# A decoder kernel: Mamba convolutions split between TensorE and VectorE, and constant products between the first score products of its 16-head attentions

## What was changed

In the attentions TensorE makes, behind each of the six `scores` that run ahead (p < 0), two (masked) or one (unmasked) product of the identity with 256 columns of x into `out_bank`, which `values` later overwrites.

In L1_attn the stream and the two convolution blocks become one block. Chunk 0 (`first`) is convolved by TensorE: for d = 0 the four taps are multiplied into the columns of in_proj (`folded`, VectorE, from a new packed parameter of 512 columns), so that four accumulated products of shifted x give the convolution at once; for d = 1 four diagonal matrices (`turned_taps`, ScalarE) are multiplied with shifted `u[0]`. Bias and Silu are one ScalarE instruction per half. Chunk 1 (`last`) is convolved by VectorE as before. TensorE's order: plain products of chunk 1, folded taps, gate products, turned taps. ScalarE's: turned_taps, half_guard, skip, Silus of d = 0, gates, select, Silus of d = 1. GpSimd clears buffers, then centres out_proj.

```diff
--- before.py
+++ after.py
@@ -795,6 +795,9 @@
             for p in range(-LEAD, NP + 3):
                 if p + LEAD < NP:
                     scores(p + LEAD)
+                if p < 0:
+                    for _ in range(2 if masked else 1):
+                        nc.tensor.matmul(out_bank[:, 0:S], K.w("ident"), K.x[:, 0:S], start=True, stop=True)
                 if 0 <= p < NP:
                     shifted(p)
                 if p % 2 == 0 and 0 <= p // 2 + 1 < NQ:
@@ -1233,63 +1236,109 @@
             middle = [sb(f"middle{d}", [2 * D_STATE, T], prep, BF16) for d in range(2)]
             ones = sb("ones", [P, S], prep)
             skip = sb("skip", [P, 2, DC, P], prep)
-            jobs = []
...
+            folded, turned_taps = (sb(n, [P, D_CONV, P], prep) for n in ("folded", "turned_taps"))
+            with ExitStack() as inner:
+                sem = Sems(nc, inner, "L1_attn_conv")
+                own, folded_ready, taps_ready = sem("dve_own"), sem("folded_ready"), sem("taps_ready")
+                plain_done, conv_done, gate_done = sem("plain_done"), sem("conv_done"), sem("gate_done")
+                convolved, u_done = sem("convolved"), sem("u_done")
+                tap_banks, plain_banks, gate_banks = K.bank[2:4], K.bank[0:2], K.bank[4:8]
+                block = inner.enter_context(nc.Block())
+                first, last = 0, 1
+                half = lambda h: slice(h * HALF, (h + 1) * HALF)
+                by_two = lambda ap: ap.rearrange("p (b s) -> p b s", b=2)
+
+                @block.tensor
+                def _(pe):
+                    def taps(weight, src):
+                        for h in range(2):
+                            for back in range(D_CONV):
+                                done = nc.tensor.matmul(by_two(tap_banks[h][:])[:, :, back:], weight[:, D_CONV - 1 - back],
+                                                        by_two(src[:, half(h)])[:, :, 0:S - back], start=(back == 0),
+                                                        stop=(back == D_CONV - 1), skip_group_check=True)
+                            done.then_inc(conv_done, 1)
+
+                    for h in range(2):
+                        nc.tensor.matmul(plain_banks[h][:], W("in_proj")[:, last * P:(last + 1) * P], x[:, half(h)],
+                                         start=True, stop=True).then_inc(plain_done, 1)
+                    pe.wait_ge(folded_ready, 1)
+                    taps(folded, x)
+                    for c in range(DC):
+                        for h in range(2):
+                            nc.tensor.matmul(gate_banks[2 * c + h][:], W("in_proj")[:, (DC + c) * P:(DC + c + 1) * P],
+                                             x[:, half(h)], start=True, stop=True).then_inc(gate_done, 1)
+                    pe.wait_ge(u_done, 2)
+                    pe.wait_ge(taps_ready, D_CONV)
+                    taps(turned_taps, u[0][:, first])
+
+                @block.scalar
+                def _(act):
+                    for j in range(D_CONV):
+                        nc.scalar.activation(turned_taps[:, j], ident, ACT.Copy, scale=W("conv_w1")[:, j:j + 1]
+                                             ).then_inc(taps_ready, 1)
+                    nc.scalar.activation(half_guard[:], K.w("guard"), ACT.Copy, scale=0.5)
+                    for side in range(2):
                         for c in range(DC):
...
+                            nc.scalar.activation(skip[:, side, c], ident, ACT.Copy, scale=W(f"D{side}")[:, c:c + 1])
+
+                    def from_taps(d):
+                        for h in range(2):
+                            act.wait_ge(conv_done, 2 * d + h + 1)
+                            nc.scalar.activation(u[d][:, first, half(h)], tap_banks[h][:], ACT.Silu,
+                                                 bias=W(f"conv_b{d}")[:, first:first + 1]).then_inc(u_done, 1)
+
+                    def from_vector(d):
+                        act.wait_ge(convolved, d + 1)
+                        nc.scalar.activation(u[d][:, last], conv[:, last], ACT.Silu).then_inc(u_done, 1)
+
+                    from_taps(0)
+                    from_vector(0)
+                    for c in range(DC):
+                        for h in range(2):
+                            act.wait_ge(gate_done, 2 * c + h + 1)
+                            nc.scalar.activation(gate[:, c, half(h)], gate_banks[2 * c + h][:], ACT.Silu)
+                    nc.scalar.activation(select[:], W("every32").unsqueeze(2).to_broadcast([P, 2 * D_STATE, P]), ACT.Copy)
+                    from_taps(1)
+                    from_vector(1)
+
+                @block.vector
+                def _(dve):
+                    chain = Chain(dve, own)
+                    for j in range(D_CONV):
+                        done = nc.vector.tensor_tensor(folded[:, j], W("in_proj")[:, first * P:(first + 1) * P],
+                                                       W("conv_rows")[:, j * P:(j + 1) * P], ALU.mult)
+                    done.then_inc(folded_ready, 1)
+                    for h in range(2):
+                        dve.wait_ge(plain_done, h + 1)
+                        done = nc.vector.tensor_copy(xin[:, last, half(h)], plain_banks[h][:])
+                    chain.link(done)
+                    for d in range(2):
+                        src = (xin, u[0])[d][:, last]
+                        if d == 1:
+                            dve.wait_ge(u_done, 3)
+                        tap = lambda j: W(f"conv_w{d}")[:, last * D_CONV + j:last * D_CONV + j + 1]
+                        cv, sv = batches(conv[:, last]), batches(src)
+                        chain.link(nc.vector.tensor_scalar(conv[:, last], src, tap(D_CONV - 1),
+                                                           W(f"conv_b{d}")[:, last:last + 1], ALU.mult, ALU.add))
+                        for back in range(1, D_CONV):
+                            done = nc.vector.scalar_tensor_tensor(
+                                out=cv[:, :, back:], in0=sv[:, :, 0:S - back], scalar=tap(D_CONV - 1 - back),
+                                in1=cv[:, :, back:], op0=ALU.mult, op1=ALU.add)
+                            if back < D_CONV - 1:
+                                chain.link(done)
+                        done.then_inc(convolved, 1)
+
+                @block.gpsimd
+                def _(pool):
+                    chain = Chain(pool, sem("pool_own"))
+                    chain.link(nc.gpsimd.memset(ones[:], 1.0))
+                    for part in (rows[0], rows[1], mirrored):
+                        chain.link(nc.gpsimd.memset(part[96:, :], 0.0))
+                    centre_out_proj(pool, W("out_proj"))
+
+                @block.sync
+                def _(sp):
+                    K.fetch_next(sp)
             stream(K, "L1_attn_xproj", [
                 copy_job(K, ("act", "dve")[h], DT_RANK + 2 * D_STATE, HALF,
                          [(W(f"x_proj{d}")[:, c * 40:(c + 1) * 40], u[d][:, c, h * HALF:(h + 1) * HALF])
@@ -2559,6 +2608,8 @@
         n = lambda name: i["L1_attn_" + name]
         p[f"L1_attn.conv_w{d}"] = chunks(n(f"conv_{b}w").reshape(-1, D_CONV))
         p[f"L1_attn.conv_b{d}"] = chunks(n(f"conv_{b}b")[:, None])
+        if d == 0:
+            p["L1_attn.conv_rows"] = np.broadcast_to(n("conv_w").reshape(-1, D_CONV)[:P].T.reshape(1, -1), (P, D_CONV * P))
 
         p[f"L1_attn.x_proj{d}"] = chunks(np.roll(n(f"x_proj_{b}w").T, -DT_RANK, 1))
         dt_proj = n(f"dt_proj_{b}w").T
```

More of the change, by code:

```diff
@@ L1235, in L1_attn @@
             skip = sb("skip", [P, 2, DC, P], prep)
-            jobs = []
-            for m in range(2 * DC):
-                for h in range(2):
-                    pairs = [(W("in_proj")[:, m * P:(m + 1) * P], halves(x)[h])]
-                    dst = (xin if m < DC else gate)[:, m % DC, h * HALF:(h + 1) * HALF]
-                    if m < DC:
-                        jobs.append(copy_job(K, "dve", P, HALF, pairs, dst))
-                    else:
-                        jobs.append(("act", P, [(0, HALF, pairs)],
-                                     lambda bank, dst=dst: nc.scalar.activation(dst, bank[:], ACT.Silu)))
@@ L1246, in L1_attn @@
-            stream(K, "L1_attn_in", jobs, on_sync=K.fetch_next, on_pool=lambda pool: centre_out_proj(pool, W("out_proj")))
-            for d in range(2):
-                src = xin if d == 0 else u[0]
-                with ExitStack() as inner:
-                    sem = Sems(nc, inner, f"L1_attn_conv{d}")
-                    own, convolved = sem("dve_own"), sem("convolved")
-                    block = inner.enter_context(nc.Block())
-                    @block.vector
-                    def _(dve):
-                        chain = Chain(dve, own)
-                        taps = W(f"conv_w{d}")
-                        for c in range(DC):
-                            tap = lambda j: taps[:, c * D_CONV + j:c * D_CONV + j + 1]
-                            cv, sv = batches(conv[:, c]), batches(src[:, c])
```

(29 more changed lines are left out.)

## The program it belongs to

```python
# L1_attn: Mamba with two directions, D_INNER = 256, D_CONV = 4
xr = x @ in_proj_w.T
xf, res = jnp.split(xr, [D_INNER], axis=-1)
xf = silu(causal_dw_conv(xf, conv_w, conv_b))         # per channel, 4 taps back in time
y = ssm(xf, res, x_proj_w, dt_proj_w, ...)            # gated by silu(res)
xb = silu(causal_dw_conv(xf, conv_b_w, conv_b_b))     # a second convolution, of the first one's result
y_b = ssm(xb, res, ..., reverse=True)
return (y + y_b) @ out_proj_w.T
# L1_xattn, L2_xattn (with an added mask or bias), L3_attn, L3_xattn (without): 16 heads of depth 8
softmax(q k^T + mask) v
```

## The kernel as it stood

| | us |
|---|---|
| median of 3 runs | 1574.84 (1573.39 to 1580.92) |
| profiled execution | 1576.1 |
| its span | 1574.3, granted clock 0.894 on average |
| TensorE, VectorE, ScalarE, GpSimd busy | 1212.7, 983.2, 885.3, 555.6 |

### One profiled run, no edit

How to read it: one execution, slowest core, us unless ns; L and a number is a source line. 1 busy time by engine, 2 the same in 40 slices (tenths; PEclk the granted TensorE clock), 3 DMA queues, 4 the chain that set the end, 5 groups by cost and what they waited for, 6 DMA issues and landing times. The chain is left out here.

```text
span 1574.3 us, 21154 instructions
## 1 busy us (share of the span) xinstructions
PE 1212.7 (77%) x6990; PEld 609.5 (39%) x6990; DVE 983.2 (62%) x1986; ACT 885.3 (56%) x1825; POOL 555.6 (35%) x681
## 2 busy tenths in 40 slices
PE   8999647166666676987656998968968988979886
PEld 3575422022222233542212653433443434724552
DVE  3673455999999936732667645545537558628752
ACT  3674143599999935874224874144724745624643
POOL 1462014488888844100224114011102223504430
PEclk9999886599999987999878999986986999999998
DMA  4000000000000015101005300025015110000000
GB/s 150 2 2 1 22 9 0 1 0 0 1 0 0 0 51 154 32 19 56 0 0 185 64 2 18 0 58 115 1 56 139 23 56 1 2 1 0 1 1 13
DMA packets 44108, 48.75 MB, mean 31 GB/s; under 512 B 3808, under 2 KB 40800, under 8 KB 42848
## 3 DMA queue, kind: packets, MB, share of 16 engines
q1 hardware_dynamic: 40688, 45.83, 10.1%
q10 hardware_dynamic: 3312, 1.57, 0.3%
HBM read 34.28 MB, written 13.11 MB: 30 GB/s over the span
## 5 line engine op out<-in xcount | busy, mean ns | idle before, releaser
L1548 POOL TENSOR_TENSOR L_attn_z<-L_attn_state,L_attn_r 128x1024 f32<-128x1024 f32 x64 | 151.0, 2360 | 21.6 <-DVE L_attn_state L1534 14.8
L1534 DVE TENSOR_TENSOR_SCAN L_attn_state<-bank,L_attn_w 128x512 f32<-128x512 f32 x128 | 149.0, 1205 | 0.0
L1445 PE MATMUL bank<-L_attn_z,const 128*128 128x512 f32 x256 | 139.4, 673 | 0.2 <-POOL L_attn_z L1552 0.2
L950 DVE CUSTOM_DVE_ANT_0 L_xattn_core_logits<-bank,L_xattn_mask 128x256 f32<-128x256 f32 x256 | 98.6, 422 | 45.7 <-PE bank L722 33.5
L1429 PE MATMUL bank<-L_attn_rows,L_attn_select 128*128 128x512 bf16 x96 | 36.3, 435 | 79.6 <-ACT L_attn_C L1497 42.9
L1485 ACT ACTIVATE L_attn_r<-L_attn_after_dt,L_attn_half_guard,L_attn_A 128x512 f32<-128x512 f32 x128 | 96.5, 802 | 0.0
L1475 ACT ACTIVATE bank<-L_attn_dt,L_attn_A 128x510 f32<-128x510 f32 x128 | 86.4, 675 | 12.9 <-DVE L_attn_state L1534 12.9
L862 ACT ACTIVATE L_xattn_core_probs<-bank 128x512 f32<-128x512 f32 x132 | 71.6, 596 | 36.3 <-PE bank L765 24.9
L1552 POOL TENSOR_TENSOR L_attn_z<-L_attn_z,L_attn_C 128x1024 f32<-128x1024 f32 x32 | 75.8, 2370 | 23.3 <-ACT L_attn_C L1497 23.3
L1515 DVE TENSOR_TENSOR L_attn_w<-bank,L_attn_udt 128x1024 f32<-128x1024 f32 x64 | 78.2, 1222 | 5.3 <-PE bank L1429 1.6
L722 PE MATMUL bank<-L_xattn_core_rows 48*128 48x256 bf16 x384 | 61.0, 303 | 18.0 <-DVE L_xattn_core_top L950 11.6
(11 more groups left out here) (506 smaller groups left out, 3062.0 us busy)
## 6 DMA issues: line engine op xcount, KB each, us to landing
L_xattn_core_rows<-L_xattn_core_slots SPq DMA_DIRECT2D x48, 96.0 KB, 2.3
L_xattn_core_rows<-L_xattn_core_slots SPq DMA_DIRECT2D x12, 384.0 KB, 5.6
weights<-in_pack_L_ffn SPq DMA_DIRECT2D x2, 2118.5 KB, 8.4
L_xattn_core_slots<-L_xattn_core_k_parts SPq DMA_DIRECT2D x24, 128.0 KB, 2.1
weights<-in_pack_L_ffn SPq DMA_DIRECT2D x1, 2824.0 KB, 11.0
L_xattn_core_slots<-L_xattn_core_q_parts SPq DMA_DIRECT2D x9, 192.0 KB, 2.2
weights<-in_pack_L_xattn SPq DMA_DIRECT2D x1, 1539.5 KB, 7.0
weights<-in_pack_L_attn SPq DMA_DIRECT2D x2, 768.0 KB, 8.5
```

The source lines that it names most:

```text
L950: last = nc.vector.tensor_tensor_reduce(logits[:, c], scores_bank[side][:, c * S:(c + 1) * S], mask[:, 2 * b + c, :], 1.0, MASKED, ALU.add ...
L1445: last = nc.tensor.matmul(y_bank[2 * c + half][:], ident, z[:, g % NS, c], start=False, stop=False, skip_group_check=True)
L1534: nc.vector.tensor_tensor_scan(state[:, g % NS, c, ::step], a_bank[c][:, ::step], w[:, g % 2, c, ::step], 0.0, ALU.mult, ALU.add).then_inc ...
L1548: nc.gpsimd.tensor_tensor(z[:, g % NS], state[:, g % NS], r[:, g % NS], ALU.mult).then_inc(z_done, 1)
```

## A guess before measuring

No engine bounds the whole; each stage has its own limit. Mamba -9.6 and constant products -4.3 sum to -13.9 us: 1562.2 from the profiled 1576.1, 1560.9 from the median 1574.84; forecast 1561, range 1554 to 1568.

## Timing with the edit

The edit saved 1.4% of the run time.

The changed kernel takes 1554.3 us, the median of four runs (1553.19 to 1560.62), beside 1576.84 for four of the kernel before; the ratio is 0.9864, 95% interval 0.9835 to 0.9892. By the two ratios it is 17 to 21 us faster. The profiled execution, the slowest of the four, took 1560.62; its span is 15.5 us shorter than that of the earlier trace rows.

What follows compares the result with a forecast made beforehand.

Steps and rivals of the forecast that it cites:

- Block, -8.7: Merged convolution block: TensorE's 22 products set the end, next start 235.9 for 244.59, 8.7 us gained, range 7.0 to 9.2.
- Rival (d): Merged block: half its gain goes to a misjudged order, selection copy or second chain; 1565 to 1569 us, chance 0.11.
- x_proj, -1.3: Products behind the merged block: all at full clock, 7.10 for 8.41 us, 1.3 gained, 0 if the clock still falls.
- all of them should run as in the first window: x_proj products: TensorE idles about 2 us, not 22, before them, so they run at full clock, 7.10 us.
- dt_proj, +0.4: 8-row products behind x_proj: same clock fall, other moment, 0.4 us lost; no fall saves about 3.6, at once costs 3.4.
- L1_xattn -1.2, L2_xattn -0.9: Masked attentions' starts: constant products raise the clock afterwards, saving 1.2 and 0.9 us; bounds 2.7 gained, 0.7 lost.
- L3_attn, 0: L3_attn's start: the wait for rows landing absorbs what is gained ahead of it; 0, bounds plus or minus 1 us.
- the fixed transfer: L3_attn: the rows' transfer hangs on SP's own queue, not TensorE, so the 2.57 us wait absorbs gains; 0.
- L3_xattn, -2.2: L3_xattn's start at 2.4 GHz: 4 x 0.2, 1.5 and 1.3 saved, 3.6 in all; 2.2 taken, bounds 0 and 3.6.
- pairs without value products are thin, so it may sink once in between: L3_xattn's pairs ahead: the clock may sink once, so 2.2 us is taken instead of 3.6.
- rival (b): Clock holds through dt_proj and all attention starts: -22.6 us at most, 1552; with half, some 1556; chance 0.15.
- Rival (c): Merged block itself runs at 1.2 GHz, each product costing 0.86 us more; all 22 give 1590 us; chance 0.04.

Runs made afterwards that it cites:

- e1: Changed kernel without the constant products, so the convolutions alone; 1572.21 us, ratio 0.9953 to the kernel before.
- e2: Kernel before with the constant products alone added; 1570.6 us, ratio 0.9949 to the kernel before.
- e4: Changed kernel with ScalarE's Silu of VectorE's second chunk placed between the two Silus of the turned taps; 1559.77 us, ratio 0.989 to the kernel before.
- e6: Changed kernel with eight more constant products ahead of batch 2's scores in L3_attn, where TensorE waits for rows; 1560.77 us, ratio 0.9885 to the kernel before.
- e7: Changed kernel with one constant product instead of two behind each pair ahead in the masked attentions; 1568.7 us, ratio 0.9943 to the kernel before.
- e9: The repeat: the changed kernel run once more, unedited; 1561.07 us, ratio 0.9893 to the kernel before.
- e3: Changed kernel with constant products of 8 rows instead of 128, same number, place and duration; 1565.36 us, ratio 0.9927 to the kernel before.
- e5: Changed kernel with dt_proj products 128 rows high instead of 8, the added weight rows zero; 1554.05 us, ratio 0.9849 to the kernel before.
- e8: Changed kernel with the edits of e4, e5 and e6 together; 1550.04 us, ratio 0.9808 to the kernel before.
- e10: Changed kernel with three more constant products in the masked attentions, at TensorE's wait for GpSimd's shifts; 1560.54 us, ratio 0.9887 to the kernel before.
- e11: Changed kernel with the edits of e8 and e10 together; 1550.13 us, ratio 0.982 to the kernel before.

## Looking back

### Why the prediction held, and where it was off

The forecast was 1561.0, the range 1554 to 1568. The median of 1554.3 is just inside the range, the repeat's 1561.07 on the forecast. That second match is in part luck: the forecast was 13.9 us below 1574.84, and the repeat's neighbours of before took 1579.62. As a gain, 13.9 was too little: the ratios give 17 to 21 us, the two halves in sum 15.5, the two spans 15.5. And it is that near because two misses cancel in part. The convolutions with x_proj and dt_proj were put at -9.6 and brought -7.4 by e1's ratio (-6.6 in the spans); the constant products were put at -4.3 and brought -8.1 by e2's ratio (-8.9 in the spans). By its steps:

- **Block, -8.7.** Measured -8.79. TensorE is the bound, ScalarE's tail is behind it, VectorE's chains are 4.7 to 5.3 us with 2.43 between them, the folds (0.90 us for all four, for a bound of 1.7) and the centring are hidden. Rival (d) did not come: the selection copy ran beside the turned taps. Of the tail, 0.94 us was in the order of the Silus (e4).
- **x_proj, -1.3.** Measured +0.3, outside the bound of 0: the clock fell in it again (0.81). The step "all of them should run as in the first window" failed here and in e1, e6, e7 and e9 (8.73 each), and held in e3, e4, e5, e8, e10 and e11 (7.03). e3, e5 and e10 have the same wait of 1.98 us ahead of it, so the wait alone does not decide; what does is open.
- **dt_proj, +0.4.** Right in kind, too small: 12.35 us for 10.47. The clock was 1.00 for the first 1.7 us of it and then 0.50, where it had been 1.00 for 3.6 us before. The bound of 3.4 us for a fall at once was in the text. The saving for no fall, "about 3.6", is a slip: 7.70 - 4 x 0.86 is 4.3, and the traces give 3.4 (7.10 us for 10.47). What the prediction left open, the reason other than idleness, is shown by e5: it is the 8 rows. The Trainium skill, "TensorE: Matmul & The Clock Gate", Part 1, has busy time hold the clock and counts no rows. The dt_proj products of 8 rows and e3 (5.25 us busy of 5.80, then 0.50) do not agree with it.
- **L1_xattn -1.2, L2_xattn -0.9.** Measured -3.47 and -1.38. For L1_xattn the upper bound of 2.7 was passed: TensorE's wait for the shifts was 0.98 us, not 2.44, and the clock held through it. That size is one execution's: over the seven profiles with the same two constants and this wait open, L1_xattn took 85.99, 86.02, 86.78, 87.01, 88.82, 89.10 and 89.22 us, in the middle 87.01, that is 2.5 less than before. The forecast mechanism exists, but only some executions show it. In the three slow ones (e4, e6, e8) the wait was 1.44 to 1.61 us and the clock fell behind it (0.52 in e6); in the other four it was 0.58 to 1.02, and the clock held behind it. In two of those four, e2 and e9, it fell for a short time among the pairs ahead instead. With the wait filled (e10, e11) L1_xattn took 86.17 and 86.12 with the clock at 1.00 throughout. Why the wait differs is open.
- **L3_attn, 0.** Measured -0.35, but not as argued. The wait of 2.57 us in the earlier trace rows did not take up what TensorE gained: it became 1.47 us, and the rows landed 1.4 us sooner after the first score product. So it was in eight profiles with constants of 128 rows (12.1 to 12.7 us; in e6 and e9 no such wait is left), and not in e1 (14.0). The second wait, which the prediction did not look at, stayed (4.50 and 4.58 us), 0.9 us sooner; behind it the clock fell in both kernels, and 0.6 us of the gain was lost again. So the step that failed is the fixed transfer. Other executions with the same code there gave 0.4 to 3.2 less than before, so the bound of 1 was too tight.
- **L3_xattn, -2.2.** Measured -3.69, the upper bound (3.6). Its three terms were off one by one: the four pairs gave 1.9 us for 0.8 (5.50 us from 1188.27 to 1193.77, before it was 7.41), the long one 1.7 for 1.5, and the time ahead of the first exponential only 0.3 for 1.3. The step that failed is "pairs without value products are thin, so it may sink once in between": it stayed at 1.00 in every profile with these constants.

So of rival (b) the attentions' half came true, in the masked ones in some executions only, and dt_proj's half did not; the truth lies between it and the forecast. Rival (c) came true for some 7 us at the block's start in two executions: e10's block took 3.04 us more than the changed kernel's, e8's 2.99 more than e4's, and the price of 0.86 us per product about holds (3.75 - 1.96 = 1.79 for two).

### What to carry to other kernels

Where one engine sets the end of a stage while another stands idle, and work is to be moved between them, work out each engine's order instruction by instruction from rows of the same shape: that gave 21.1 us for the block's 21.02. Where TensorE's work is thin, look at the granted clock behind the thin stretch before looking at engines; a few products of full height in its idle time can be worth more than they cost, and products of few rows can be made full height with zeros (7.10 us for 9.63 to 12.70 here). Look at several executions of a stretch before giving a small difference a cause.

### What the runs showed of the hardware

- The height of the products matters to the clock: with 128 rows dt_proj ran at 1.00 throughout, with 8 rows and TensorE as busy it fell to 0.50 in places in each of ten profiles (9.63 to 12.70 us for 7.10).
- The falls of the clock do not come at the same place in each execution of the same code: x_proj took either 7.03 or 8.73 us in the merged kernels, the block 21.02 or, at a low start, 24.06, and the block's first product stood between 213.10 and 218.05 us from the start, with nothing ahead of it changed. Differences of some 5 us between the spans of single executions are therefore no evidence; what carries a reading here is what repeats, such as the block's 21.02 us (23.07 and 24.06 only at a low start) and L3_xattn's 62.85 to 63.31.
- VectorE's first step of a chain took 1.32 us beside GpSimd's last memset and the start of its centring, and 0.81 in the second chain; it was hidden here, and which of the two shares what was not tried.
